# Weight pieces of later head groups loaded in pairs in the "ahead" steps, and the last chunk's attention placed one projection later

## What was changed

Group 0 is as before. In groups 1 to 3 the pieces are issued two in each of the steps 1 to 6, all 12 of them: WQ in steps 1 and 2, WK of the next group (in group 3 the first block of WO) in 3 and 4, WV of the next group (the second block of WO) in 5 and 6. Before, one was issued in each of the steps 0 to 11, and in group 3 two in each of the steps 8 to 11 and one in each of the steps 12 to 15. The blocks of WO change places: blocks 0 and 1 now lie in slots C and D, and blocks 2 and 3 in `xlna`, which comes free after the last ahead step; these two are issued one piece a step in the steps 8 to 15 of group 3. No piece is issued in the own steps of groups 1 and 2. In the output projection `score(31)`, `attend(31)` and VectorE's work for them each come after the next column block.

```diff
-    WO = [xlna[:, 0:8192], xlna[:, 8192:16384], slotC[:, :], slotD[:, :]]
+    WO = [slotC[:, :], slotD[:, :], xlna[:, 0:8192], xlna[:, 8192:16384]]
...
-            if g and x < 4:
-                if x == 0:
-                    e.wait_ge(s("proj_mm"), own(g - 1, 7, 0) + 1)
-                load_piece(wq_h, g, x, WQ[g], "wq_landed")
-            first = 5 if g == 0 else 4
-            if x == first and g:
+            if g == 0 and 5 <= x < 9:
+                load_piece(wk_h, 1, x - 5, WK[1], "wk_landed")
+            if g == 0 and 9 <= x < 13:
+                load_piece(wv_h, 1, x - 9, WV[1], "wv_landed")
+            if g and x == 1:
                 e.wait_ge(s("proj_mm"), own(g - 1, 7, 2) + 1)
-            if g < 3 and first <= x < first + 4:
-                load_piece(wk_h, g + 1, x - first, WK[g + 1], "wk_landed")
-            if g < 3 and first + 4 <= x < first + 8:
-                load_piece(wv_h, g + 1, x - first - 4, WV[g + 1], "wv_landed")
-            if g == 3 and 4 <= x < 8:
-                load_piece(wo_h, 2, x - 4, WO[2], "wo_landed2")
-            if g == 3 and 8 <= x < 12:
-                load_piece(wo_h, 3, x - 8, WO[3], "wo_landed3")
+            for c in (2 * x - 2, 2 * x - 1) if g and 1 <= x < 7 else ():
+                if c < 4:
+                    load_piece(wq_h, g, c, WQ[g], "wq_landed")
+                elif c < 8 and g < 3:
+                    load_piece(wk_h, g + 1, c - 4, WK[g + 1], "wk_landed")
+                elif c < 8:
+                    load_piece(wo_h, 0, c - 4, WO[0], "wo_landed0")
+                elif g < 3:
+                    load_piece(wv_h, g + 1, c - 8, WV[g + 1], "wv_landed")
+                else:
+                    load_piece(wo_h, 1, c - 8, WO[1], "wo_landed1")
             if g == 3 and x == 8:
                 e.wait_ge(s("proj_mm"), ahead(3, 7, 1) + 1)
             if g == 3 and 8 <= x < 12:
-                load_piece(wo_h, 0, x - 8, WO[0], "wo_landed0")
+                load_piece(wo_h, 2, x - 8, WO[2], "wo_landed2")
             if g == 3 and 12 <= x < 16:
-                load_piece(wo_h, 1, x - 12, WO[1], "wo_landed1")
+                load_piece(wo_h, 3, x - 12, WO[3], "wo_landed3")
...
                 project(outward(t, n), lambda h: OT[:, o_cell(h, t)], WO[n])
-                if t == 0 and n == 1:
+                if t == 0 and n == 2:
                     score(31)
-                if t == 0 and n == 2:
+                if t == 0 and n == 3:
                     attend(31)
...
-                if t == 0 and n == 0:
+                if t == 0 and n == 1:
                     decay_q(31)
-                if t == 0 and n == 1:
+                if t == 0 and n == 2:
                     mask(31)
-                if t == 0 and n == 2:
+                if t == 0 and n == 3:
                     keep_o(31)
                     mean_square_o(7)
```

## What the kernel has to compute

```python
# x: (4, 2048, 2048); Wq, Wk, Wv, Wo: 2048 x 2048; W1, W3: 8192 x 2048; W2: 2048 x 8192
def attn(x):                       # x already layer-normed
    q, k, v = heads(x @ Wq), heads(x @ Wk), heads(x @ Wv)   # 16 heads of 128
    q, k = rotary(q), rotary(k)
    for each chunk of 128 tokens:  # the state kv is carried from chunk to chunk
        inter = (q_i * q_decay) @ kv
        intra = ((q_i @ k_i.T) * dmask) @ v_i
        o_i   = inter + intra
        kv    = r_C * kv + (k_i * k_decay).T @ v_i
    return rms_norm(o) @ Wo
def ffn(x):
    hidden = fwht(silu(x @ W1.T) * (x @ W3.T))
    return hidden @ W2.T
x = x + attn(layernorm(x))
x = x + ffn(layernorm(x))
```

## Where the time went without the edit

| | |
|---|---|
| measured time, median of three | 2157.99 us |
| the profiled execution's own time | 2157.9 us |
| span of the profiled execution, slowest core (5) | 2156.3 us |
| spans of the eight cores | 2144.9 to 2156.3 us |
| TensorE busy | 2087.0 us, 97% |
| VectorE / ScalarE / GpSimd busy | 38% / 11% / 12% |
| TensorE's share of the chain that ended last | 92% |
| DMA `qkT<-qtok` in that chain | 2% |
| median landing of one transpose into `qkT` | 2.5 us |
| mean granted clock, 8 cores | 0.996 to 0.997 |

### Profiler output for the unedited kernel

One profiled execution on the slowest core, in us unless ns is written; L12 is line 12 of the kernel. 1 busy time (PEld: TensorE's weight loads), 2 busy tenths in 40 slices (PEclk: granted clock), 3 DMA queues, 4 the chain that ended last, 5 costly groups with the idle time before them and its releaser, 6 DMA issues.

```text
span 2156.3 us, 27955 instructions; the slowest of 8 cores (2144.9 to 2156.3 us)
## 1 busy us (share of the span) xinstructions
PE 2087.0 (97%) x10352; PEld 974.1 (45%) x10352; DVE 813.3 (38%) x1305; ACT 243.1 (11%) x370; POOL 268.6 (12%) x476
## 2 busy tenths in 40 slices
PE   3989999999999999999999999999999989999999
PEld 1445444444444444444444444444444434444444
DVE  3655334343245431121422134423322592343442
ACT  1222011010011111111111111111111000000000
POOL 1222333333331000000000000000000000000000
PEclk9999999999999999999999999999999999999999
DMA  8763532434554544444444444444444563666562
GB/s 190 177 150 69 94 70 53 89 62 78 83 93 124 165 145 88 78 72 75 75 73 79 70 78 71 76 76 72 78 69 78 175 196 121 193 173 213 171 213 78
DMA packets 114275, 236.26 MB, mean 110 GB/s; under 512 B 59104, under 2 KB 59232, under 8 KB 110048
## 3 DMA queue, kind: packets, MB, share of 16 engines
q0 software_dynamic: 27648, 100.68, 28.5%
q1 hardware_dynamic: 73824, 93.35, 14.8%
q10 hardware_dynamic: 12672, 40.46, 5.6%
HBM read 305.74 MB, written 16.78 MB: 150 GB/s over the span
## 4 chain that ended last, share of the span: by engine, by line
PE 92%; DMA 5%; DVE 2%; issue 1%; POOL 0%; ACT 0%; DVEq 0%; ACTq 0%; SPq 0%; POOLq 0%
PE pP L536 27%; PE pg L688 20%; PE pl L697 20%; PE p L704 19%; DMA qkT<-qtok 2%; DMA slotB<-wv_t 2%; PE pX L545 1%; PE pg L675 1%; PE pg L676 1%; DMA tables_s<-tables 1%; PE pA L581 1%; DMA xland<-xa 0%; PE pS L554 0%; DVE xln L1087 0%; DVE mom L887 0%
## 5 line engine op out<-in xcount | busy, mean ns | idle before, releaser
L688 PE MATMUL pg<-xln,wb 128*128 128x512 bf16 x2016 | 445.4, 379 | 0.0
L697 PE MATMUL pl<-xln,wb 128*128 128x512 bf16 x2016 | 445.4, 379 | 0.0
L704 PE MATMUL p<-wb,hid 128*128 128x512 bf16 x1856 | 404.4, 380 | 6.8 <-DVE hid L1069 4.0
L1098 DVE TENSOR_TENSOR htmp<-gsil,pl 128x1024 bf16<-128x1024 bf16 x64 | 78.2, 1221 | 655.9 <-PE pl L697 643.8
L688 PEld LDWEIGHTS pg<-xln,wb 128*128 128x128 bf16 x2016 | 197.3, 98 | 237.9
L697 PEld LDWEIGHTS pl<-xln,wb 128*128 128x128 bf16 x2016 | 197.3, 98 | 237.9
L704 PEld LDWEIGHTS p<-wb,hid 128*128 128x128 bf16 x1856 | 181.5, 98 | 228.6 <-issue 12.2
L1086 DVE TENSOR_TENSOR wb<-w2land 128x512 bf16<-128x512 f32 x128 | 88.1, 689 | 177.3 <-PE p L704 170.0
L864 ACT ACTIVATE gsil<-pg 128x1024 bf16<-128x1024 f32 x64 | 65.6, 1025 | 771.1 <-PE pg L688 771.1
L1068 DVE TENSOR_TENSOR hid<-hid 128x1024 bf16<-128x1024 bf16 x160 | 110.1, 688 | 9.7 <-ACT hid L856 0.2
L916 DVE TENSOR_TENSOR rotc<-pP,tables_s 128x256 f32<-128x256 f32 x96 | 40.6, 423 | 187.6 <-PE pP L536 187.4
(11 more groups left out here) (98 smaller groups left out, 1668.7 us busy)
## 6 DMA issues: line engine op xcount, KB each, us to landing
wb<-w_t POOLq DMA_DIRECT2D x128, 512.0 KB, 5.1
w2land<-w_t SPq DMA_DIRECT2D x128, 512.0 KB, 4.1
xland<-xa SPq DMA_DIRECT2D x8, 1024.0 KB, 10.0
xs<-x ACTq DMA_DIRECT2D x8, 1024.0 KB, 6.3
xp_s<-xs ACTq DMA_DIRECT2D x8, 1024.0 KB, 4.6
xland<-x ACTq DMA_DIRECT2D x6, 1024.0 KB, 6.4
xlna<-wo_t POOLq DMA_DIRECT2D x8, 512.0 KB, 7.4
xln<-xp_s ACTq DMA_DIRECT2D x16, 256.0 KB, 14.0
```

Of the source, the lines that this page charges most:

```text
L688: mm = e.matmul(pg[par][:, HALF[half]], wb1[par][:, k * 128:(k + 1) * 128], xln[:, col(k, half)], start=(k == 0), stop=(k == 15))
L697: mm = e.matmul(pl[par][:, HALF[half]], wb3[par][:, k * 128:(k + 1) * 128], xln[:, col(k, half)], start=(k == 0), stop=(k == 15))
L704: return e.matmul(p8[tc][:, :], hid[:, hs:hs + 128], w2_tile(mblk, d, p), start=(at == 0), stop=(at == 63))
L1098: e.tensor_mul(htmp[par][:, :], gsil[par][:, :], pl[par][:, :]).then_inc(s("gated"), 1)
```

## Forecast, written ahead of the run

The prediction took TensorE to bound the kernel: gains of 2.5, 4.8 and 2.2 us make 9.5, less a new wait of about 1.5, net 8 us less. It predicted 2150 us, range 2146 to 2156.

## Measured

The kernel needs nearly the same time, 0.39% less.

The changed kernel takes 2149.47 us, where the kernel before takes 2158.07 us beside it: a ratio of 0.9961, with a 95% interval of 0.9947 to 0.9974. It is faster by 8.6 us (5.6 to 11.4 by the interval), and the forecast was 8. The times are medians of all executions; in some of these the cores of one die ran at a lower granted clock and took longer, and the ratios leave those out.

What follows compares the result with a forecast made beforehand.

Steps and rivals of the forecast that it cites:

- the sum: On TensorE's chain: 9.5 us gained, against a new wait of about 1.5 us; net 8 us less.
- Two waits of about 1.25 us in groups 1 and 2: TensorE's waits for transposed Q at the first own chunk's scores in groups 1 and 2: should go, 2.5 us.
- The long wait in group 3: TensorE's 6.1 us wait for transposed Q at group 3's first own chunk's scores: about 1.25 stays, a gain of 4.8.
- The low clock after the long wait: The projection of 16 matmuls after group 3's 6.1 us wait takes 5.66 us, otherwise 3.46: 2.2 us should go.
- The last chunk's attention, one projection later: Attention 3.46 us later delays the second token block's load of x; TensorE's transposes after the layer norm wait about 1.5 us.
- The way to the other side: Two pieces a step fill the queue, GpSimd rotates K late: 25 us against the 8, about 2175 us; slower has 0.07.
- pieces in the same own step: At each of three waits for transposed Q, GpSimd issues pieces in that own step: one in groups 1 and 2, two in 3.

## Looking back

### Why the prediction was right

The change made the kernel faster by 8.6 us (2158.07 to 2149.47 us), and the main cause is this: beside the transpose of the first own chunk's Q, GpSimd now issues no weight piece in groups 1 and 2, where it issued one, and one in group 3, where it issued two. TensorE stands and waits for that transpose, and it lands sooner. The proof is a kernel with all the loads of before, in which only the pieces of step 9, the second own step, came later, after that transpose had landed. The stage of the change, from the first matmul of group 1 to the first of the feed-forward's gate (median of the eight cores), took 558.0 us there instead of 568.8 us; the changed kernel takes 560.8.

Term by term, on core 5, for which the sum was made:

- **Two waits of about 1.25 us in groups 1 and 2 should go.** Both went, 2.5 us (8.6 us of waits less the longest of 6.1). The Q transpose there lands in 2.5 us instead of 5.8 and 5.6.
- **The long wait in group 3 should fall from 6.1 to about 1.25 us, as one piece is left where there were two.** It fell to 1.2 us. The three landings make a series: 2.5 us with no piece beside the transpose, 5.83 with one, 10.66 with two. Over the eight cores the landing is 2.5 to 2.6 us in groups 1 and 2 after the change, 5.3 to 6.3 there before it, and 9.2 to 11.8 in group 3 before it.
- **The low clock after the long wait should go, 2.2 us.** It went: the first projection after it takes 3.46 us instead of 5.66. The view by stretches of the kernel before (length, TensorE busy, granted clock, DMA share, GB/s) shows what came first:

```profile
588.00:592.00 4.00, 0.94 (x5) 1.00 1.09 111
592.00:595.00 3.00, 0.00 (x0) 0.68 0.53 103
595.00:598.00 3.00, 2.98 (x11) 0.50 0.21 44
598.00:600.00 2.00, 2.00 (x6) 0.52 0.00 0
600.00:602.00 2.00, 2.00 (x20) 1.00 0.00 0
```

  TensorE runs out of work near 589 us, the granted clock falls to 0.50, the 1.2 GHz level, and stays there until about 600 us. After the wait of 1.2 us that is left the clock stays at 1.00.
- **The last chunk's attention, one projection later, should cost about 1.5 us.** It costs 1.2 to 1.6 us on every core, at the second layer norm's first transposes. ScalarE issues the second token block's load of x behind the last chunk's root (a small step of its RMS norm, on the same engine), and the root came later. With that load issued ahead of the root the wait was gone, and the stage took 559.35 us instead of 560.8. With the weight order changed and the attention left where it was, it took 559.35 us too. So this part of the change only cost time.

The sum was 9.5 - 1.5 = 8.0 us less. The stage lost 8.4 us on core 5 (569.5 to 561.1), 8.0 us as the median of the eight cores, and 7.2 to 8.9 us by core. The terms were right; that the sum and the median agree to the tenth is luck, as the waits for the transposed Q alone ran from 7.6 to 9.5 us by core before the change, and from 6.4 to 9.3 us in an execution with the same loads and only the attention later.

The way to the other side, that two pieces a step would hold up GpSimd and through it the rotation of K, did not come about. GpSimd's timeline after the change shows three of the six pairs of group 2 on core 5, each issued in 1.13 us for two and a step of 7.13 us apart:

```profile
390.33 1.13 POOL L427 DMA_DIRECT2D slotE<-wk_t  x2
397.46 1.13 POOL L427 DMA_DIRECT2D slotA<-wv_t  x2
404.59 1.13 POOL L427 DMA_DIRECT2D slotA<-wv_t  x2
```

In the same stretch the DMA engines are busier than before, and TensorE is not held up. From 360 to 420 us, before (length, then busy time of TensorE, its weight loads, VectorE, ScalarE and GpSimd, granted clock, DMA share, GB/s):

```profile
360.00:420.00 60.00, 60.00 (x322) 28.91 (x320) 19.68 (x39) 3.68 (x9) 18.31 (x32) 1.00 0.51 92
```

and after:

```profile
360.00:420.00 60.00, 60.00 (x318) 28.85 (x317) 20.16 (x40) 3.46 (x9) 22.18 (x38) 1.00 0.69 126
```

The median landing of the four WQ pieces of group 2 rose there from 5.8 to 7.4 us, and TensorE waits for none of them.

One point the prediction had too broadly. It spoke of pieces in the same own step, and the trace says more closely that it is the moment of one issue. In the kernel before, the piece of step 9 in group 1 started 0.2 us ahead of the Q transpose (287.35 and 287.55 us) and the piece of step 10 started 2.4 us behind the next one (301.93 and 299.53), and only the first delayed a transpose that TensorE stood and waited for. To move the loads out of the own steps was therefore more than was needed: moving the four pieces of step 9 in the three groups by about 4 us saved 10.8 us of the stage, against 9.45 for the new order of the weights without the later attention, and 8.0 for the whole change. The moved pieces then held up the next K transpose (6.8 us to land instead of 2.5 in group 3 on core 5), which TensorE needed only 4 us after it had landed there; on core 3 it left a wait of 0.4 us.

How a piece delays the transpose shows in the packets of the two queues, in the kernel before on core 5. A Q transpose is 544 packets. With no piece beside it (299.53 us) all of them start between 1.07 and 2.17 us after its own start. With one piece (287.55 us) none starts in the first 3.35 us, while 75 packets of the piece do; then all 544 start within 2.0 us, among 69 of the piece. With two (584.11 us) they start between 3.29 and 10.09 us, among 215 of the pieces. The transpose has landed 0.4 to 0.6 us after its last packet in all three. So it is the transpose's own packets that come late, and not the report of its end; what holds the first of them back by over 2 us stays open.

The Trainium skill (DMA: Bandwidth & Descriptors, section Queues, rings and completion order) says that each DMA engine takes turns, packet by packet, between the queues it has work for. The trace agrees in so far as, from the transpose's first packet on, packets of both queues start in the same stretch (544 and 69 within 2.0 us); that none of the transpose's starts before 3.35 us is not explained by it. The same section of the Trainium skill says that the write which reports a transfer complete lands only after every earlier write of that engine, across its queues. The trace shows no delay of that kind here: the report comes 0.4 to 0.6 us after the transpose's last packet, with pieces beside it or without.

### What to carry to other kernels

When an engine waits for a small transfer whose landing varies, look at what another queue issues within a few tenths of a microsecond of it, and move that issue behind the landing before moving whole loads to other stages. Then look at which transfer it meets there: here it was a transpose with 4 us to spare. A wait that is followed by a lower TensorE clock costs more than its own length (2.2 us more behind the wait of 6.1 us, nothing behind that of 1.2), so the longest of several waits can be worth more than its share. When work is moved later, look at everything that stands behind it in each engine's program order: here a load of x stood behind a small ScalarE operation, and 3.5 us of delay came out as a wait of 1.2 to 1.6 us on TensorE.

### What the runs showed of the hardware that was not expected

The landing of a transpose of the same size goes up with the number of 512 KB pieces issued beside it, and more for the second than for the first: 2.5, 5.83 and 10.66 us on core 5. A piece issued 2.4 us behind it adds nothing (2.5 us). Two pieces issued about 3 us ahead of a K transpose, in the later own steps of group 3 before the change, still add to it: it lands in 5.3 to 5.5 us. One piece 3.6 us ahead adds little (2.7 us).

The eight cores reach the same place after the first group at quite different times, 205.9 to 217.2 us after their first instruction in the kernel before, and 206.8 to 219.9 us in the kernel with the pieces of step 9 issued later. That spread is larger than the whole effect, and the total of the slowest core contains it; the stage itself agreed between the eight cores within 1.5 us before and within 0.6 us in the changed kernel.
